# Edge weights of a graph softmax in a PSUM bank, sums in three banks

## What was changed

ScalarE now makes the exponential twice: first into a contiguous PSUM area `factors`, which the weighing reads, and then into `V` as before, for the denominators. The eight results of the sums lay two to a PSUM bank in four banks (places 256 apart); they now lie three, three and two to a bank in three banks, 170 apart, and the fourth bank holds `factors`. PE waits before the first result of each bank for the last add of that bank's old results, of the group before.

```diff
+            factors = flatA[:, 3 * BANK:3 * BANK + HG].rearrange("p (g h) -> p g h", g=G)
+            places = [flatA[:, j // 3 * BANK + j % 3 * STRIDE:][:, 0:VW] for j in range(G)]
...
             def act_weight(eng, p):
+
                 eng.wait_ge(*bound(p.g))
+                eng.wait_ge(*values(p.g - 1))
+                eng.activation(factors, by_head(below[:, p.q, 0:HG]), ACT.Exp).then_inc(factor.sem, 1)
                 eng.wait_ge(*sums(p.g - 2))
...
             def pe_sums(eng, p):
                 eng.wait_ge(*values(p.g))
+                eng.wait_ge(*weight(p.g))
                 eng.wait_ge(*onehot32(p.g))
                 for j in range(G):
-                    if j % 2 == 0:
-                        eng.wait_ge(*added(p.g - 1, j + 1))
-                    ins = eng.matmul(psA[:, j, 0:VW], O[:, p.q, j, :], V[:, p.q, j, 0:VW], start=True, stop=True)
+                    if j % 3 == 0:
+                        eng.wait_ge(*added(p.g - 1, min(j + 2, G - 1)))
+                    ins = eng.matmul(places[j], O[:, p.q, j, :], V[:, p.q, j, 0:VW], start=True, stop=True)
                 ins.then_inc(sums.sem, 1)
...
             def dve_values(eng, p):
-                eng.wait_ge(*weight(p.g))
+                eng.wait_ge(*factor(p.g))
+                eng.wait_ge(*sums(p.g - 2))
                 v = V[:, p.q, :, 0:VW].rearrange("p g (h c) -> p g h c", h=h)
-                eng.tensor_tensor(v[:, :, :, 0:C], heads(GT[:, p.k, :, f0:f0 + D], h),
-                                  v[:, :, :, C:C + 1].to_broadcast([P, G, h, C]), ALU.mult).then_inc(values.sem, 1)
+                eng.tensor_tensor(v[:, :, :, 0:C], heads(GT[:, p.k, :, f0:f0 + D], h), wide(factors, C), ALU.mult)\
+                   .then_inc(values.sem, 1)
...
-                    eng.tensor_tensor(a, a, psA[:, j, 0:VW], ALU.add).then_inc(added.sem, 1)
+                    eng.tensor_tensor(a, a, places[j], ALU.add).then_inc(added.sem, 1)
```

## The computation

```python
# third layer, called twice; 16 heads of 8
e = leaky_relu(al_s[src] + al_d[dst], 0.2)
m = segment_max(e, dst)
ex = exp(e - m[dst])
denom = segment_sum(ex, dst)
out = segment_sum(xh[src] * (ex / (denom[dst] + 1e-16))[:, :, None], dst)
# fourth layer; 2 heads of 64
alpha = (q[dst] * k[src]).sum(-1) / sqrt(C)
a = exp(alpha - segment_max(alpha, dst)[dst])
agg = segment_sum(a[:, :, None] * v[src], dst) / max(segment_sum(a, dst), 1e-16)
```

## Baseline

| | |
|---|---|
| time, median of 3 | 5391.83 us (5386.81 to 5393.17) |
| the profiled execution | 5394.51 us, span 5392.7 us |
| PE busy | 3343.7 us (62%) |
| DVE (VectorE) busy | 3023.8 us (56%) |
| ACT (ScalarE) busy | 1646.1 us (31%) |
| POOL (GpSimd) busy | 3470.0 us (64%) |
| granted TensorE clock, mean | 0.651 |

### One profiled run, no edit

How to read it: one execution, slowest core, us unless ns; L and a number is a source line. 1 busy time by engine, 2 the same in 40 slices (tenths; PEclk the granted TensorE clock), 3 DMA queues, 4 the chain that set the end, 5 groups by cost and what they waited for, 6 DMA issues and landing times. The chain is left out here.

```text
span 5392.7 us, 118318 instructions
## 1 busy us (share of the span) xinstructions
PE 3343.7 (62%) x30932; PEld 2805.0 (52%) x30933; DVE 3023.8 (56%) x8646; ACT 1646.1 (31%) x5862; POOL 3470.0 (64%) x3550
## 2 busy tenths in 40 slices
PE   1555555567777775566666646666666456666664
PEld 0444444446656664455555535555555345555554
DVE  4222222342222225577777777777777967777777
ACT  1222222232222223444444444444444311111111
POOL 1777777337777770777777717777776076666663
PEclk9666666556666665566666656666666667777776
DMA  4333333123333330434434413444443054444442
GB/s 119 103 107 103 107 103 107 51 78 104 106 104 106 104 95 22 115 109 110 112 107 112 108 51 107 110 112 108 112 109 88 33 152 136 139 138 137 137 138 83
DMA packets 331557, 564.01 MB, mean 105 GB/s; under 512 B 79101, under 2 KB 149773, under 8 KB 331438
## 3 DMA queue, kind: packets, MB, share of 16 engines
q0 software_dynamic: 124288, 289.37, 20.6%
q1 hardware_dynamic: 207170, 273.48, 16.4%
HBM read 490.38 MB, written 72.84 MB: 104 GB/s over the span
## 5 line engine op out<-in xcount | busy, mean ns | idle before, releaser
L1014 POOL DMA_INDIRECT GT<-table,srcI x3520 | 3455.7, 982 | 1804.6 <-issue 1044.9
L1327 PE MATMUL psA<-V,O 128*128 128x144 f32 (+1 forms) x4224 | 968.8, 415 | 44.7 <-DVE acc L1438 35.3
L1327 PEld LDWEIGHTS psA<-V,O 128*128 128x128 f32 x4224 | 900.4, 305 | 107.6 <-DVE acc L1438 74.3
L1438 DVE TENSOR_TENSOR acc<-acc,psA 128x144 f32 (+1 forms) x2112 | 625.0, 296 | 276.4 <-DVE acc L1438 12.1
L1055 DVE TENSOR_TENSOR acc<-acc,psA 128x1032 f32 (+1 forms) x176 | 214.8, 1221 | 686.8 <-PE psA L1134 680.5
L1179 DVE TENSOR_TENSOR prod<-psD,GT 128x1024 f32<-128x1024 f32 x88 | 107.8, 1224 | 679.6 <-DMA GT<-table,srcI 679.6
L1046 PE MATMUL psA<-zerob 1*128 1x258 bf16 (+1 forms) x704 | 178.7, 405 | 487.4 <-issue 454.9
L1318 PE MATMUL psS<-newM,Ot 128*128 128x16 bf16 (+1 forms) x6336 | 210.0, 175 | 431.4 <-DVE newM L1405 431.4
L1318 PEld LDWEIGHTS psS<-newM,Ot 128*128 128x128 bf16 x6336 | 186.4, 102 | 487.4 <-DVE newM L1405 487.4
L1261 ACT COPY nodeM<-newM 128x16 f32 x1408 | 307.6, 218 | 356.5 <-ACT nodeM L1261 230.4
L1192 PE MATMUL psD<-nodeQ,Ot 128*128 x2112 | 284.0, 266 | 132.5 <-DVE prod L1179 126.7
(11 more groups left out here) (219 smaller groups left out, 4952.5 us busy)
## 6 DMA issues: line engine op xcount, KB each, us to landing
Ob<-onehots SPq DMA_DIRECT2D x352, 256.0 KB
Ot<-onehots_turned SPq DMA_DIRECT2D x352, 256.0 KB
GT<-table,srcI POOLq DMA_INDIRECT x3520
onehots<-Ob SPq DMA_DIRECT2D x88, 256.0 KB
onehots_turned<-Ot SPq DMA_DIRECT2D x88, 256.0 KB
first<-first_dram SPq DMA_DIRECT2D x176, 64.0 KB
first_dram<-GT SPq DMA_DIRECT2D x18, 384.0 KB, 5.2
table<-GT SPq DMA_DIRECT2D x40, 144.0 KB, 1.9
```

Source lines behind the costliest of these rows:

```text
L1014: eng.indirect_dma_start(out=GT[:, p.k, j, 0:table.shape[1]], out_offset=None, in_=table, in_offset=bass.IndirectOffsetOnAxis(ap=srcI[:, p ...
L1327: ins = eng.matmul(psA[:, j, 0:VW], O[:, p.q, j, :], V[:, p.q, j, 0:VW], start=True, stop=True)
L1438: eng.tensor_tensor(a, a, psA[:, j, 0:VW], ALU.add).then_inc(added.sem, 1)
```

## Measured

New time over old: 1.0086, so slower.

| | before | after |
|---|---|---|
| time, median of 10 | 5390.34 us (5386.45 to 5395.80) | 5430.95 us (5427.65 to 5454.55) |
| ratio, from all the runs | | 1.0086, 95% interval 1.0072 to 1.010 |
| span of the profiled execution | 5392.7 us | 5418.0 us |

By the medians the changed kernel is 40.6 us slower, which is a ratio of 1.0075. Its profiled execution took 5419.7 us, less than any of the ten timed ones, so the trace holds only part of the loss.

What follows compares the result with a forecast made beforehand. The prediction took VectorE to bound the 16-head rounds; 176 rounds times 0.2 us, 35 us, on top of the time before (measured median 5390.34 us) gave 5425 us, range 5375 to 5448, with nothing added for the 2-head pass.

Steps and rivals of the forecast that it cites:

- VectorE sets the 16-head rounds, and nothing on it changes in length: 16-head passes: VectorE sets the round of about 10.65 us; its operations stay, the weighing booked at no change.
- The sums start one add (0.42 us) later, and PE's slack before the maxima absorbs 0.23 us, so 0.2 us a round reaches VectorE: 35 us.: 16-head passes: sums wait for three adds, 0.425 us later; slack takes 0.23 us; 176 rounds times 0.2 are 35 us.
- a longer wait for `psD`: 16-head rounds: the remaining 0.2 us reaches psD and lengthens VectorE's regular wait before lg, 0.44 us.
- Nothing changes in the 2-head pass, since the sums start there long after the adds.: 2-head pass: the sums start long after the adds, behind psD's matmuls, so no change in time.
- "some us" for wait instructions: Added wait instructions, no place named: they may cost some us.
- The exponential done twice fits ScalarE's idle time.: ScalarE: the extra exponential comes first and fits its idle time; no cost booked.
- The rival, gathers freed from the weighing set a faster pace.: 16-head gathers, 1.59 to 0.94 us, if setting the pace: 176 rounds times 0.65 us off, 5278 us; chance of faster 0.20.

Runs made afterwards that it cites:

- the weights in PSUM alone: Against the changed kernel: weights in psD's second bank, 16-head passes only; sums back in four banks, waiting as before; PE's wait for the weights stays; 5429.19 us, ratio 1.0058.
- the three banks alone: Kernel before with only the three-bank places and their waits on the adds; weights stay in V and the weighing reads them there; 5416.42 us, ratio 1.0045.

## Afterwards

### Why the forecast was right in its size and wrong in one of its parts

The main cause: PE's sums wait for three of VectorE's adds of the group before instead of two, because a PSUM bank holds three of their places. With that wait alone put into the kernel before, the time rose from 5392.35 to 5417.10 us, 25 of the 41 us lost. The other 16 us are one wait instruction on PE, for the count of the weights, which never has to wait: the changed kernel without it took 5415.12 instead of 5430.95 us. That division adds up medians of different sets of runs, with the changed kernel's own from 5427.65 to 5454.55 us, so it holds to a few us.

- *VectorE sets the 16-head rounds, and nothing on it changes in length.* Borne out. The weighing takes 1.21 to 1.22 us with the operand in SBUF or in PSUM, and the weights in PSUM alone left the passes at 933.0 and 932.3 us (933.6 and 932.4 before). The round before lasts 10.73 us (933.6 us in 87), a little more than the 10.65 us of the forecast.
- *The sums start one add (0.42 us) later, and PE's slack before the maxima absorbs 0.23 us, so 0.2 us a round reaches VectorE: 35 us.* The mechanism was right, the slack was undersized. The start moved by 0.45 us and the round grew by 0.15 us; a wait longer by two adds made it 0.55 us. About 0.3 us are absorbed, and the term is 25 us. The forecast read the slack from the idle time of PE's matmuls for the maxima, 0.23 us a round; the weight loads for the same matmuls were idle for 0.50 us a round before and for 0.13 us after the change, so there was more to give up. The loss was also expected to show as a longer wait for `psD`, before VectorE makes the logits (`lg`). That wait stayed at 0.44 us, and a new one came one step earlier, where VectorE reads the maxima (`pen`): 25 waits, 4.7 us, in 55 rounds. That is 0.09 us of the 0.15 us a round; the rest stands in no listed wait.
- *Nothing changes in the 2-head pass, since the sums start there long after the adds.* Wrong, and this is the step that failed. That the adds don't matter there is borne out: with the wait for three adds alone the pass took 998.3 us, 997.5 before. But the same step has the sums right behind psD's matmuls (the row read for it shows neither them nor the maxima), and that is the path: PE works through psD, sums and maxima with hardly a gap, and VectorE waits for the maxima before `pen`, in 43 of 78 rounds before and for 36 us. PE's one wait for the weights, put alone into the kernel before, made that all 75 rounds and 69 us, and the pass 1034.3 us long. The forecast allowed "some us" for wait instructions, without saying where; it was 16 us in the changed kernel.
- *The exponential done twice fits ScalarE's idle time.* Borne out: with PE's wait taken out the changed kernel, second exponential included, matches the three banks alone (5415.12 and 5416.42 us, in different sets of runs, each with its own runs of before at 5392 to 5393 us).
- *The rival, gathers freed from the weighing set a faster pace.* The first half came true: the gather that starts inside the weighing fell from 1.59 to 0.94 us. It gave nothing: with the weights in PSUM alone the 16-head passes took 933.0 and 932.3 us, as before, and GpSimd waited for VectorE to release a buffer (41.4 us in 600). The stretched gather had filled time that GpSimd had to spare.

The two errors, 10 us too much in the 16-head passes and 16 us too little in the 2-head one, nearly cancelled, so that the total came out 6 us from the forecast's 5425 us is in part luck. That places go to a bank in threes is what forces the longer wait. The Trainium skill, PSUM — Partial Sum Buffer, section "PSUM bank collisions raise a hardware error", says that two engines must not access one bank in the same partitions at once, whatever the addresses, so a matmul has to wait for all the reads of its bank. No run here tries to do without that wait.

What stays open: PE's wait cost 37 us in the kernel before (5392.98 to 5429.91 us) and 16 us in the changed one. The gap before the sums grew by 0.11 us a round in both. In the profiled execution of the changed kernel that was the whole cost, 9.5 us; in the kernel before, the sums also took 0.37 us a round longer, at a lower granted clock. No run shows what decides between the two. The timed runs of the changed kernel took 8 to 35 us more than its profiled execution; which pass they lost it in wasn't recorded.

### What to carry to other kernels

Packing results more densely into PSUM banks makes the producer wait for more of the consumer's reads: multiply the consumer's time for one result by the results added to a bank, and hold it against the producer's slack up to the next thing that the bounding engine reads. Read that slack from the idle time of PE's weight loads as well as from that of its matmuls. In each pass by itself, look for the engine that works without idle gaps; where its queue is the path, count the wait instructions that a change adds to it, even those that never wait, and leave out a wait that another one already implies. Contention that a trace shows is worth removing only where the engine held up is the one that sets the pace.

### What the runs showed of the hardware that had not been expected

- A semaphore wait that is already met took PE's sequencer 51 ns, and the gap before the sums grew by 0.11 us. On a path of PE's it cost 0.42 us a round (36.8 us in 87 rounds), nearly four times the gap: the sums took 0.37 us a round more, and the granted clock over 4400 to 5300 us was 0.69 in place of 0.72. The mean clock is a coarse sign, though: with the weights in PSUM alone it was 0.71 at the same length of the pass.
- The same 0.11 us can cost no more than itself: in the profiled execution of the changed kernel the sums took 2.80 us a round, 2.77 us without the wait, and the pass 1000.0 in place of 990.5 us. The times spread more with the wait in place: 5387.61 to 5395.24 us for before, 5400.85 to 5431.33 us with the weights in PSUM alone, 5427.65 to 5454.55 us for the changed kernel. With the wait alone they didn't, 5427.87 to 5431.00 us.
- A gather that starts during a VectorE product of two SBUF operands takes 1.6 to 1.7 us instead of 0.94, while one that starts 0.13 us ahead of the same product, in the 2-head pass, takes 0.95 us.
